# Attention scores in products of 64 queries with 192 keys instead of 128 queries with 256

### Which function is being tuned?

```python
mask = (q_idx >= k_idx) & (q_idx - k_idx <= WINDOW - 1)      # WINDOW = 128
scale = 1.0 / np.sqrt(HD)                                    # HD = 16
scores = jnp.einsum('bqhd,bkhd->bhqk', q, k) * scale
scores = jnp.where(mask[None, None, :, :], scores, jnp.float32(-jnp.inf))
probs = jax.nn.softmax(scores, axis=-1)
o = jnp.einsum('bhqk,bkhd->bqhd', probs, v).reshape(b, s, h)
return o @ Wo
```

### What does the change do?

The products with the keys are cut in two by their queries: queries 0 to 63 of the tile, which are the first 64 columns of the array, and 64 to 127. Each half is multiplied with the 192 keys that its queries can see (the first tile of a later sequence: 64 and 128 keys). The first two tiles of the kernel keep their form. The order of the loops is pair member, half, row tile. The scores that are no longer written lie outside the window; nothing else in the kernel is changed.

```diff
+HALF_P = P // 2
...
+def windows(t):
+
+
+    here = t % JT * P
+    if t == 0:
+        return [(P, slice(0, P), slice(0, P))]
+    if t == 1:
+        return [(0, slice(0, P), slice(0, 2 * P))]
+    if t % JT == 0:
+        return [(P, slice(HALF_P * h, HALF_P * (h + 1)), slice(0, HALF_P * (h + 1))) for h in range(2)]
+    return [(HALF_P * h, slice(HALF_P * h, HALF_P * (h + 1)), slice(here - P + HALF_P * h, here + HALF_P * (h + 1))) for h in range(2)]
...
                 for cc in range(PAIR):
-                    for i in range(CH):
-                        rows = slice(PROWS * i, PROWS * (i + 1))
-                        if t % JT == 0:
-                            dst, keys = scores[:, i, cc, 1, :], kT[rows, cc, n, 0, :]
-                        else:
-                            dst = scores[:, i, cc, :, :].rearrange("p t k -> p (t k)")
-                            keys = kT[rows, cc, n, t % JT - 1:t % JT + 1, :].rearrange("p t k -> p (t k)")
-                        last = pe.matmul(dst, qT[rows, n, :], keys, start=True, stop=True)
+                    for first, queries, keys in windows(t):
+                        for i in range(CH):
+                            rows = slice(PROWS * i, PROWS * (i + 1))
+                            flat = kT[rows, cc, n, :, :].rearrange("p t k -> p (t k)")
+                            dst = scores[queries, i, cc, :, :].rearrange("p t k -> p (t k)")[:, first:first + keys.stop - keys.start]
+                            last = pe.matmul(dst, qT[rows, n, queries], flat[:, keys], start=True, stop=True)
                 last.then_inc(p_s[n], 1)
```

### Where does the old version spend its time?

The page is one execution under the profiler, slowest core; times in us unless marked ns, Lnnn a source line. Parts: engine busy times, 40 slices in busy tenths (PEclk is TensorE's granted clock), DMA queues, the critical chain, the costliest instruction groups (busy, mean ns, idle before and its releaser), DMA issues.

```text
span 277.1 us, 7486 instructions
## 1 busy us (share of the span) xinstructions
PE 256.1 (92%) x2518; PEld 194.3 (70%) x2518; DVE 220.9 (80%) x484; ACT 143.0 (52%) x393; POOL 162.7 (59%) x250
## 2 busy tenths in 40 slices
PE   8766889999999999999999999999999999897863
PEld 7535566777777777878777777777777768675642
DVE  2598999888898797979889898979888978877341
ACT  2334555565555656455665655655655654624320
POOL 2066999648384466667693757666874564526000
PEclk9999999999999999999999999999999999999999
DMA  7994000000000000000000000000000000000000
GB/s 214 333 338 162 2 1 1 2 0 21 4 19 4 19 2 22 1 21 2 6 17 0 21 0 21 2 22 2 19 2 22 0 4 19 2 21 1 21 20 19
DMA packets 7893, 9.80 MB, mean 35 GB/s; under 512 B 1568, under 2 KB 6704, under 8 KB 7728
## 3 DMA queue, kind: packets, MB, share of 16 engines
q1 hardware_dynamic: 6768, 8.41, 8.9%
q10 hardware_dynamic: 1088, 0.92, 1.4%
HBM read 7.22 MB, written 2.11 MB: 34 GB/s over the span
## 4 chain that ended last, share of the span: by engine, by line
PE 81%; DVE 6%; ACT 2%; issue 2%; POOL 0%; DVEq 0%; ACTq 0%; POOLq 0%
PE ps L251 38%; PE ps L246 21%; PE ps L319 11%; PE ps L341 5%; PE ps L340 5%; DVE ps L936 2%; DVE negm L942 1%; DVE shifted L948 1%; ACT hmT L703 1%; ACT kT L654 1%; DVE rr L925 0%; DVE obuf L1034 0%; ACT h2T L611 0%; ACT onT L680 0%; DVE x L967 0%
## 5 line engine op out<-in xcount | busy, mean ns | idle before, releaser
L1417 POOL TENSOR_SCALAR_AFFINE_SELECT own_p<-expT 128x512 f32<-128x512 f32 x64 | 41.7, 661 | 20.7 <-ACT expT L669 20.6
L1411 POOL TENSOR_SCALAR_AFFINE_SELECT prev_p<-expT 128x512 f32<-128x512 f32 x48 | 31.9, 675 | 37.3 <-ACT expT L669 37.2
L669 ACT ACTIVATE expT<-ps 128x512 f32<-128x512 f32 x64 | 36.7, 596 | 25.5 <-PE ps L246 24.9
L251 PE MATMUL ps<-wqkv_s,hT 128*128 128x512 f32 (+1 forms) x128 | 46.8, 491 | 1.8 <-DMA wqkv_s<-wqkv 0.7
L948 DVE TENSOR_TENSOR shifted<-ps,negm 128x512 f32<-128x512 f32 x64 | 42.9, 684 | 0.8
L246 PE MATMUL ps<-ident,shifted 128*128 128x128 f32 x256 | 39.4, 278 | 3.3 <-DVE shifted L948 1.9
L942 DVE TENSOR_REDUCE negm<-ps 128x8 f32<-128x1024 f32 x32 | 39.2, 1224 | 2.8
L246 PEld LDWEIGHTS ps<-ident,shifted 128*128 128x128 f32 x256 | 29.1, 141 | 12.7 <-DVE shifted L948 5.5
L251 PE MATMUL ps<-up_s,h2T 128*128 128x264 f32 (+1 forms) x128 | 35.5, 401 | 1.1 <-ACT h2T L611 1.1
L1372 POOL TENSOR_TENSOR rs<-ve,pow_s 128x1 f32<-128x1 f32 x32 | 17.6, 551 | 30.9 <-DVE ve L983 19.0
L936 DVE COPY_PREDICATED ps<-take_prev,ps 128x1024 f32<-128x1024 uint8 x24 | 29.4, 1225 | 7.0 <-PE ps L319 6.8
(11 more groups left out here) (88 smaller groups left out, 433.1 us busy)
## 6 DMA issues: line engine op xcount, KB each, us to landing
out<-obuf SPq DMA_DIRECT2D x16, 128.0 KB, 1.7
xs<-x SPq DMA_DIRECT2D x3, 512.0 KB, 8.9
wmod_s<-wmod SPq DMA_DIRECT2D x1, 1024.0 KB, 11.4
gates<-gate_rows SPq DMA_DIRECT2D x1, 1024.0 KB, 4.9
wqkv_s<-wqkv SPq DMA_DIRECT2D x1, 768.0 KB, 8.0
wmod_s<-wmod ACTq DMA_DIRECT2D x1, 512.0 KB, 4.2
up_s<-up_t SPq DMA_DIRECT2D x1, 512.0 KB, 11.4
down_s<-down SPq DMA_DIRECT2D x1, 512.0 KB, 12.7
```

Source lines behind the costliest of these rows:

```text
L251: last = pe.matmul(dst, lhs_t(k), rhs(k), start=(k == 0), stop=(k == parts - 1))
L669: act.activation(expT[:, c, :, :].rearrange("p h q -> p (h q)"), ps[:, B_T[c], :], ACT.Exp).then_inc(a_exp[c], 1)
L1411: pool.affine_select(out=prev_p[:, c, :, :], in_=expT[:, c, :, :], compare_op=ALU.is_ge, fill=0.0, base=-1, pattern=[[0, CH], [-1, P]], ch ...
L1417: pool.affine_select(out=own_p[:, c, :, :], in_=expT[:, c, :, :], compare_op=ALU.is_ge, fill=0.0, base=0, pattern=[[0, CH], [1, P]], chann ...
```

### What were the times without the change?

| what | before |
|---|---|
| time, median of 3 runs | 280.65 us |
| the profiled execution's own time | 278.84 us |
| its span in the profile | 277.1 us |
| granted TensorE clock, mean | 1.0 of full speed |
| TensorE (PE) busy | 256.1 us, 92% |
| its weight loads (PEld) | 194.3 us, 70% |
| VectorE (DVE) busy | 220.9 us, 80% |
| GpSimd (POOL) busy | 162.7 us, 59% |
| ScalarE (ACT) busy | 143.0 us, 52% |
| score products, L319 | 512 records, 33.3 us busy, 374 ns mean of one |

### What was predicted before the run?

TensorE was taken to bound the kernel where the change acts: 22 groups x 0.21 = 4.6 us less, of which three quarters, 3.4 us, arrive, giving 277.3 us, range 275.3 to 286 us.

### What happened to the run time?

Faster: a run takes 1.4% less time than it did.

| what | before | after |
|---|---|---|
| time, median (lowest to highest) | 280.78 us (278.72 to 280.94), 4 runs | 276.08 us (274.43 to 277.63), 4 runs |
| ratio, 95% interval | | 0.9862 (0.982 to 0.9904) |
| the profiled execution: time, span | 278.84, 277.1 us | 277.39, 275.7 us |
| mean granted clock in it | 1.0 | 0.981 |
| TensorE records of the score products | 512 | 960 |

The kernel became faster, by 4.7 us between the medians and by 1.4% by the ratio, whose interval leaves out 1. The changed kernel ran once more on another occasion: 274.8 us (274.2 to 275.07) against 279.39 us, ratio 0.9828 (0.9795 to 0.986). The two intervals overlap.

A forecast was written before the change was run, and what follows sets the result against it.

The forecast's parts named there:

- what a group saves: Score products at L319: a changed group falls from 1.08 to 0.87 us; 22 x 0.21 = 4.6 us less.
- the share of it that reaches the end: Whole kernel: three quarters of the gain, 3.4 us, arrives, since TensorE does not bound the head and the tail.
- the two column tiles stream side by side: Score groups: both column tiles of one row tile run at once, so the streamed part falls from 0.84 to 0.63 us.
- the products with the values: Evidence for column tiles side by side: 8 records of 128 columns take 0.22 us; never below 27 ns per record.
- 0.24 us fixed and 0.63 us streamed: Changed score group of 32 records of 192 columns: fixed part plus streamed columns, 0.87 us in all.
- the six groups of later first tiles: Score groups with products of 64 and 128 columns: side by side they cost what they did.
- the argument on the tail: End of the kernel: not bound by TensorE, like the head, so only three quarters of the gain was taken.
- The rival that records have a pace: Score groups: 27 ns per record, 1.12 us per group, 3.6 us more, 284.3 us; chance of slower by over 1% 0.32.
- The weaker rival: Score groups: only four tiles ever stream at once, 1.50 us per group, 291 us; no chance of its own given.

### Why was the prediction right?

The prediction was a gain of 3.4 us, to 277.3 us; the medians differ by 4.7 us in the first comparison and by 4.6 us in the second. Direction and mechanism were right, and two terms were too small: what a group saves, and the share of it that reaches the end.

**The main cause.** The group of scores holds TensorE, the engine that bounds the kernel, for less time: 0.84 us instead of 1.08 us, in 22 of the 32 groups, 5.3 us in all, most of which reached the kernel's time. It does so because each array tile streams 192 columns of keys instead of 256, which makes 0.21 of the 0.24 us. With the fewer keys alone and the queries not split the group took 0.86 us and the kernel 274.88 us; with the split alone and all keys kept it took 1.05 us and the kernel 278.84 us, where the kernel before took 279.76 us.

**That the two column tiles stream side by side** was inferred from the products with the values. It holds: with both halves put in one column tile, all else equal, the group took 1.46 us and the kernel 287.66 us. The Trainium skill, "TensorE: Matmul & The Clock Gate", Part 3 (packing small matmuls), says that matmuls at different tile positions, row and column, run at once; these runs agree, with 0.84 us against 1.46 us.

**The size of a group.** 0.24 us fixed and 0.63 us streamed were expected, 0.87 us. Measured lengths are 0.42, 0.84, 1.05 and 1.46 us for 64, 192, 256 and 2 x 192 columns per tile and product of halves: 0.42 us per 128 columns, as expected, over a fixed part of 0.20 to 0.21 us. With whole products (0.66, 0.86 and 1.08 us for 128, 192 and 256) the fixed part is 0.23 to 0.24 us. So the halves themselves save some 0.03 us per group, which the prediction lacked. The weight loads of the halves last 132 ns instead of 184 ns, which may be why; it was not tried apart. And the six groups of later first tiles, which the prediction took to cost what they did, fell from 0.66 to 0.62 us. All groups together saved 22 x 0.24 + 6 x 0.04 = 5.5 us where 4.6 us were expected. On what the fixed part is, the Trainium skill, "TensorEngine Tiling (Array Packing)", Key Properties, says that a change of the tiling mode drains the engine; 0.2 us at each group would fit, but no run here separates it.

**The share that reaches the end** was put at three quarters of the gain, with the argument that TensorE does not bound the head and the tail. Between executions of both kernels at a mean clock of 0.994 (279.19 and 274.66 us in the mean) 4.5 us of the 5.5 us arrived, and 4.6 to 4.7 us between the medians: a little over four fifths. Three quarters of 5.5 us would have been 4.1 us, so of the 1.2 us by which the prediction fell short some 0.7 us belong to the length of a group and the rest to the share. Where the changed groups lie explains the share. The first of them starts at 46 us, behind the head, since the first two tiles keep their form. From there to the last but one group, twenty of them and the six of first tiles, the kernel after gained 4.74 us in the trace of its second run (46.13 to 239.63 us before, 46.38 to 235.14 us after), where 20 x 0.24 + 6 x 0.04 = 5.0 us: nearly all. VectorE, with 5.93 to 7.06 us of work in stretches of 7.5 to 7.6 us, did not take TensorE's place there. For the last two groups the argument on the tail was right. In the kernel before the last group ends just as VectorE's merge of its scores starts; in the kernel after, VectorE comes to that merge from other work:

```profile
247.64 1.12 PE ps L319 x16
248.78 1.24 DVE ps L936
```

```profile
243.80 0.42 DVE on L973
244.22 1.15 DVE ps L948
```

From the start of the last but one group to this merge the kernel before took 248.78 - 239.63 = 9.15 us and the kernel after 244.22 - 235.14 = 9.08 us: 0.07 us of the 0.48 us that two groups saved.

**The rival that records have a pace** of 27 ns and would make the kernel slower, 284.3 us: refuted. In the kernel after, 32 records stream in 0.84 us; with only 64 keys left to each half they stream in 0.42 us, 13 ns per record. The 27 ns of the products with the values were no more than the length of 128 columns in four tiles (0.42 us for 16 records, 26 ns each), not a limit of issue. The rival should have had less weight: the same number comes out of both readings, so that row could not bear it. The weaker rival, four streams at most, needed 1.50 us; one shared column tile gave 1.46 us.

**What the prediction did not have** is the clock in the head and at the end. It moves single executions by up to 3 us: 274.66 us in the mean at 0.994, 277.5 us at 0.981, of the same kernel. Two of the four executions after the change were at 0.981 in the first comparison and none in the second, which is enough to put the first ratio, 0.9862, above the second, 0.9828; their intervals overlap.

### What carries over to other kernels?

Products that contract over 32 rows cost a fixed part per group plus the columns that the most loaded array tile must stream. So cut the stationary side in as many column tiles as lets each half leave out moving columns that only the other half needs; the further instructions showed no price here down to 13 ns per record. Only two halves were tried. But the halves must land on different output partitions: in the same ones they cost 74% more (1.46 against 0.84 us). When judging what a gain per stage brings, list where in the span the changed instances lie, and ask of the last ones whether the engine is still what the chain waits for: here twenty groups kept nearly all of their gain and the last two lost most of it.

### What did the runs show of the hardware that was not expected?

- In the head the granted clock fell to half in traces of both kernels, where TensorE had been busy 1.41 to 1.50 of 3 us between 15 and 18 us, for stretches that differ from one execution of the same program to the next. In the kernel before it did not fall at all in the first trace, with 1.49 us busy in that stretch, and it did in another with 1.44 us (a mean clock of 0.985).
- At the end the last product of the experts, eight records, takes 1.97 us at the full clock and 3.06 or 3.55 us when the clock falls in it.
- Halving the columns of the weights shortened the fixed part of a group by 0.03 us even where the streamed columns stayed the same (1.08 to 1.05 us).
